# Three odd groups of router edges, done ahead of the loop over pairs of count blocks instead of behind it

## The chip, the cores and the metric

The kernel runs on one core of a Trainium2 chip. A core has five engines with a queue of instructions each: PE (TensorE, matrix products), DVE (VectorE), ACT (ScalarE), POOL (GpSimd) and SP (which here only issues DMAs). The metric is the device time of one execution in microseconds (us); lower is better. The profile is of one execution.

## The reference, cut to what matters

A graph layer and a linear attention layer are added to x, and on the result a router with attention over graph edges chooses two of four experts for each node:

```python
edge_index = jnp.stack([src, dst])
xn = _layernorm(x, axis=-1)
x = x + gnn(xn, edge_index, ...) + mix(xn[None], ...)[0]
x = x + ffn(_layernorm(x, axis=-1)[None], ..., L0_ffn_edge_index)[0]
...
# in ffn: 131072 router edges, softmax over the edges of each destination
e = jax.nn.leaky_relu(a_src[src] + a_dst[dst], negative_slope=0.2)
...
agg = jax.ops.segment_sum(msg, dst, num_segments=M)
```

The router's edges come unsorted. The kernel sorts them by destination: it works out, for each edge, its place in the sorted list, and writes the edge's source there.

## The kernel before

The kernel is a row of phases (`nc.Block`), each ended by a barrier of all engines. This case is about one phase, called the pair phase here. It has two tasks that share the engines.

**The neighbour sums.** For each of 25 pairs of node blocks (`NPAIR`), DVE builds one-hot rows (`onehots`, eight rounds a pair), PE multiplies them to counts in PSUM (`build`, sixteen steps a pair), ACT copies the counts to SBUF (`counts`), and one pair later PE multiplies the counts with the node features (`multiply`, 98 matmuls a pair), ACT and DVE add the two halves (`highs`, `sums`), and SP stores 128 KB twice (`store`).

**The places of the router's edges.** The 131072 edges make `NG` = 128 groups of eight columns of 128 edges. For a group, SP loads its destinations, spread to all partitions (`spread`, 256 KB); DVE builds five one-hot tiles (`place`); PE makes running counts (`prefix`); ACT copies them (`places`); PE looks up each edge's rank (`lookup`); DVE turns it into a place (`rank`, three instructions, the last writes `edge_place`); and POOL writes eight columns of sources to DRAM by those places (eight `scatter` instructions a group, `edge_place` counted by the semaphore `r["po"]`). POOL does the first `EARLY` = 96 groups in this phase. The last 32 groups' sources and places are copied by DVE at the phase's end (L1162, L1163, into the tile named attention), and POOL scatters these 256 columns in the next phase (L1309). The phase after that begins with gathers by the sorted list.

`steps` lays out the loop: a first few pairs written out, then a hardware loop of two pairs a turn, then one more step for the stages that lag by one pair (`multiply`, `highs`, `sums`, `store`). Each pair carries five groups, `PG` = 128 // 25 = 5, woven between the steps of the sums by `group_steps`; `lookup` and `rank` run one group behind `place` and `prefix`. 25 times 5 is 125, so three groups are left over. `group_rest` does them, on each engine behind everything of the loop:

```python
for t in range(NPAIR * PG, NG + max(lag for lag, _ in stages)):
    for lag, work in stages:
        if t - lag < NG:
            work(t - lag, (t - lag) % 2, (t - lag) // 2)
```

The order of the work on each engine is the order of the code. On SP a `spread` for group g waits until DVE has used the group two before it, and the queue of SP at the phase's start is: one store of a column of degrees to DRAM (L1066, 4 bytes a row, `deg_out`), then the spreads. DVE's first instructions of the phase wait for two small iotas of POOL, which `place` needs too.

Of the kernel before, what the change touches and what calls it, by code (L numbers as in the profile page):

```python
# [32 lines left out]
def hold(eng, sem, value):  # L33

    eng.wait_ge(sem, value)
    if not isinstance(value, int):
        eng.nop(nofuse=True)


def after(b, k):  # L40

    return not isinstance(b, int) or b >= k
# [47 lines left out]
def build(nc, x, src, dst, gnn_w, gnn_b, w_qkv, w_out, b_out, w_gat, att_src, att_dst, b_gat,  # L90
# [8 lines left out]
    DH = 64  # L99
    HM = INNER // DH  # L100
    NE, _, FF = w1.shape
    FT = FF // P
    HT = NE * FT
# [63 lines left out]
    with top:  # L167
# [26 lines left out]
        NG = RT // J  # L194
# [13 lines left out]
        with ExitStack() as st:  # L208
# [5 lines left out]
            work = sb(st, "work", [P, 7 * RT])  # L214
# [616 lines left out]
        NPAIR = (NB + 1) // 2  # L831
# [185 lines left out]
        with ExitStack() as st:  # L1017
# [26 lines left out]
            PG = NG // NPAIR  # L1044
            assert PG % 2 == 1

            def group_steps(stages, i):

                def body(b, q, m):
                    for lag, work in stages:  # L1050
                        c = i - lag
                        if after(b, 1) or c >= 0:
                            work(b * PG + c, (q + c) % 2, m * PG + (q * PG + c) // 2)
                return body

            def group_rest(stages):

                for t in range(NPAIR * PG, NG + max(lag for lag, _ in stages)):
                    for lag, work in stages:
                        if t - lag < NG:  # L1060
                            work(t - lag, (t - lag) % 2, (t - lag) // 2)

            @block.sync
            def _(sp):
                with nc.allow_non_contiguous_dma(reason="a column of degrees"):
                    sp.dma_start(ACC[:, D:D + 1].rearrange("(b p) c -> p b c", p=P), deg[:, :].unsqueeze(2)).then_inc(s["deg_out"], 16)  # L1066

                def store(m, q, h):
                    for j in range(2):
                        hold(sp, s["ns"], m * 2 + (j + 1))  # L1070
                        sp.dma_start(ACC[bass.ds((m * 2 + j) * P, P), 0:D], ns[:, j, :]).then_inc(ns_out[j], 16)


                def spread(g, q, m):
                    if after(g, 2):
                        hold(sp, r["oh2"], g * 5 - 5)
                    sp.dma_start(brl[:, q, :], RDL[bass.ds(g * (J * P), J * P)].partition_broadcast(P)).then_inc(br_in[q], 16)

                steps(sp, [*((0, group_steps([(0, spread)], i)) for i in range(PG)), (1, store)], NPAIR)
                group_rest([(0, spread)])  # L1080
                for j in range(2):
                    sp.wait_ge(ns_out[j], 16 * NPAIR)
                sp.wait_ge(s["deg_out"], 16)
# [13 lines left out]
            @block.vector  # L1097
            def _(dve):
                for q in range(2):
                    nc.vector.memset(ohh[:, q, :, :], 0.0).then_inc(s["hz"], 1)  # L1100
                dve.wait_ge(s["iota"], 2)
                dve.wait_ge(s["hz"], 2)
                TT, TS = nc.vector.tensor_tensor, nc.vector.tensor_scalar
                TS(before[:, :], upper[:, :], PLACE, None, ALU.mult).then_inc(r["mask"], 1)
                dve.wait_ge(r["mask"], 1)

                def onehots(g):
                    def body(m, q, h):
                        u = g % 2
                        if after(m, 1) or g >= 2:  # L1110
                            hold(dve, s["cnt_ps"], m * ROUNDS + 2 * (g - 1))
                        ids = lambda t, a, b: t[a:b, bass.ds(m, 1), g * 2 * G:(g + 1) * 2 * G, :].rearrange("p a b c -> p (a b) c")
                        one_hot(nc, ohl[:, u, :, :], ids(lot, 0, P), iol[:, :]).then_inc(s["oh"], 1)
                        for j in range(2):
                            a, b = j * SLOT, (j + 1) * SLOT
                            one_hot(nc, ohh[a:b, u, :, j * HB:(j + 1) * HB], ids(hit, a, b), iol[a:b, 0:HB]).then_inc(s["oh"], 1)
                    return body

                def sums(m, q, h):
                    for j in range(2):  # L1120
                        hold(dve, s["hs"], m * 2 + (j + 1))
                        if after(m, 1):
                            hold(dve, ns_out[j], m * 16)
                        nc.vector.scalar_tensor_tensor(out=ns[:, j, :], in0=pm[:, j, D:2 * D], scalar=1.0 / (UP * DOWN), in1=hs[:, j, :],  # L1124
                                                       op0=ALU.mult, op1=ALU.add).then_inc(s["ns"], 1)


                def place(g, q, m):
                    if after(g, 2):
                        hold(dve, r["po"], g - 1)  # L1130
                        hold(dve, r["pz"], g - 1)
                    hold(dve, br_in[q], m * 16 + 16)
                    low = loc[:, bass.ds(g * J, J), :]
                    one_hot(nc, dlo[:, q, :, :], low, iol[:, :]).then_inc(r["oh2"], 1)
                    one_hot(nc, dhi[:, q, :, :], hic[:, bass.ds(g * J, J), :], iol[:, 0:HB]).then_inc(r["oh2"], 1)
                    TT(same[:, q, :, :].rearrange("p n (w t) -> p n w t", t=2), low.unsqueeze(2).to_broadcast([P, J, P // 2, 2]),
                       brl[:, q, :].rearrange("p (n w t) -> p n w t", n=J, t=2), ALU.is_equal).then_inc(r["oh2"], 1)
                    TS(dlt[:, q, :], brl[:, q, :], pid[:, 0:1], None, ALU.is_equal).then_inc(r["oh2"], 1)
                    hold(dve, r["oh2"], g * 5 + 3)
                    TT(same[:, q, :, :], same[:, q, :, :], before[:, :].unsqueeze(1).to_broadcast([P, J, P]), ALU.mult).then_inc(r["oh2"], 1)  # L1140

                def rank(g, q, m):
                    hold(dve, r["pz"], g + 1)
                    TT(tz[:, q, :].rearrange("p (a b) -> p a b", a=J), dhi[:, q, :, 0:NB], pz[:, 0:J * NB].rearrange("p (a b) -> p a b", a=J), ALU.mult).then_inc(r["tz"], 1)
                    hold(dve, r["tz"], g + 1)
                    l = chain(dve, r["rk"], g, 1)
                    l(nc.vector.tensor_reduce(z[:, q, :], tz[:, q, :].rearrange("p (a b) -> p a b", a=J), AX, ALU.add))
                    TS(place_of[:, bass.ds(g * J, J)], z[:, q, :], 1.0 / PLACE, None, ALU.mult).then_inc(r["po"], 1)


                work, i = [(0, place), (1, rank)], 0
                stages = []
                for g in range(ROUNDS // 2):
                    stages.append((0, onehots(g)))
                    if i < PG and g >= (3 * i + 3) // 2:
                        stages.append((0, group_steps(work, i)))
                        i += 1
                assert i == PG
                steps(dve, [*stages, (1, sums)], NPAIR)
                group_rest(work)  # L1160
                dve.wait_ge(r["po"], NG)
                nc.vector.tensor_copy(late_src[:, :], sic[:, EARLY * J:RT])  # L1162
                nc.vector.tensor_copy(late_place[:, :], place_of[:, EARLY * J:RT])  # L1163

            @block.scalar
            def _(act):
# [23 lines left out]
                stages = []  # L1190
                for g in range(ROUNDS):
                    stages.append((0, counts(g)))
                    if g % 3 == 0 and g > 0:
                        stages.append((0, group_steps([(0, places)], g // 3 - 1)))
                steps(act, [*stages, (1, highs)], NPAIR)
                group_rest([(0, places)])

            @block.tensor
            def _(pe):
# [52 lines left out]
                stages = []  # L1252
                for g in range(ROUNDS):
                    stages += [(0, build(g)), (1, multiply(g))]
                    if g % 3 == 1 and g < ROUNDS - 1:
                        stages.append((0, group_steps([(1, lookup)], g // 3)))
                    if g % 3 == 0 and g > 0:
                        stages.append((0, group_steps([(0, prefix)], g // 3 - 1)))
                steps(pe, stages, NPAIR)
                group_rest([(1, lookup), (0, prefix)])  # L1260

# [566 lines left out]
```

## Time and profile before

| | before |
|---|---|
| median of 3 runs | 3144.83 us (3138.5 to 3150.74) |
| the profiled execution: time, span | 3145.99 us, 3143.9 us |
| busy in the span: PE, DVE, ACT, POOL | 2278.4 us, 1955.0 us, 926.7 us, 2093.0 us |
| mean granted TensorE clock | 0.848 of 2.4 GHz |

Busy time is an average over phases with different limits, so it does not say which engine a given phase waits for. The pair phase lies between 528 and 1675 us of the span, the next (the node phase) until 2027 us, and the last phase fills the rest. Times of rows below are us from the start of the span.

### The profile page before, as it was taken

Reading aid. Unit: us, or ns where it says so; the run is one execution under the profiler, and the core shown is the slowest. Engines: PE = TensorE matmul, PEld = TensorE weight load, DVE = VectorE, ACT = ScalarE, POOL = GpSimd, SP = SyncE. Lnnn points to the kernel's source line nnn. Section 1 sums busy time; section 2 is a strip of 40 time slices with the busy share of each in tenths; the row PEclk is TensorE's granted clock in tenths of the full one; section 3 lists DMA queues with packets and bytes.
Section 4 is the critical chain, followed back from the end, with each engine's and each line's share of the span. In section 5 each row is a group of like instructions: output and inputs, shape, how many; then the busy total and the mean of one; then the engine's idle time right before and its main releaser. Section 6 shows DMA issues by size and latency. Waiting matters only on the chain. (4 is left out here: it accounts for less than half of the span.)

```text
span 3143.9 us, 52152 instructions
## 1 busy us (share of the span) xinstructions
PE 2278.4 (72%) x16304; PEld 1727.5 (55%) x16304; DVE 1955.0 (62%) x4255; ACT 926.7 (29%) x1591; POOL 2093.0 (67%) x2094
## 2 busy tenths in 40 slices
PE   2888853788888888888884977067766677666773
PEld 1444442556555655556563867056655566555663
DVE  7778777988888888888863348023344433444335
ACT  1334302333333333333330122032233222332222
POOL 0124351777777777777775777677777777777774
PEclk7889855899999999999996995588888888888886
DMA  7502231111111111111115320311222222222222
GB/s 200 176 27 80 57 38 15 39 39 31 41 34 37 30 41 37 37 31 37 39 27 128 82 56 1 60 35 35 44 39 40 39 40 44 39 40 39 40 44 42
DMA packets 193513, 155.56 MB, mean 49 GB/s; under 512 B 95683, under 2 KB 167748, under 8 KB 193239
## 3 DMA queue, kind: packets, MB, share of 16 engines
q1 hardware_dynamic: 116407, 102.27, 12.6%
q0 software_dynamic: 67776, 43.36, 8.2%
q10 hardware_dynamic: 9216, 8.58, 0.9%
q8 instruction: 50, 0.82, 0.1%
q14 instruction: 64, 0.52, 0.1%
HBM read 121.90 MB, written 40.21 MB: 52 GB/s over the span
## 5 line engine op out<-in xcount | busy, mean ns | idle before, releaser
L1012 POOL DMA_INDIRECT router_src_sorted<-edge_src,edge_place x768 | 853.7, 1112 | 268.1 <-issue 247.8
L1623 POOL DMA_INDIRECT gather_rows<-router_table,gather_index x800 | 781.5, 977 | 244.8 <-issue 243.5
L1221 PE MATMUL ps_sums<-x_parts,counts 128*128 128x512 f16 x2450 | 632.2, 398 | 1.7 <-DVE sums L1124 1.7
L1654 PE MATMUL ps_hidden<-x1n_cols,w_sb 128*128 128x256 f32 (+1 forms) x1600 | 399.1, 414 | 302.9 <-ACT hidden L1690 296.9
L1654 PEld LDWEIGHTS ps_hidden<-x1n_cols,w_sb 128*128 128x128 f32 x1600 | 333.6, 214 | 364.5 <-ACT hidden L1690 305.9
L1172 ACT CAST counts<-ps_counts 128x800 f16<-128x800 f32 x400 | 329.3, 825 | 508.1 <-PE ps_counts L1209 507.2
L1221 PEld LDWEIGHTS ps_sums<-x_parts,counts 128*128 128x128 f16 x2450 | 313.8, 142 | 153.6 <-issue 32.0
L1741 DVE TENSOR_TENSOR slot_scores<-node_rows,slot_mask 128x328 f32<-128x328 f32 (+1 forms) x25 | 12.4, 497 | 590.6 <-DMA node_rows<-router_rows_sorted,router_starts 590.6
L1669 PE MATMUL ps_expert_out<-w_sb,hidden 128*128 128x256 f32 x1568 | 357.3, 381 | 0.0
L1209 PE MATMUL ps_counts<-high_onehot,low_onehot 128*128 128x100 bf16 x3200 | 225.7, 217 | 180.7 <-DVE high_onehot L62 177.6
L1669 PEld LDWEIGHTS ps_expert_out<-w_sb,hidden 128*128 128x128 f32 x1568 | 299.7, 191 | 51.0
L1012 POOL DMA_INDIRECT router_src_sorted<-attention x256 | 255.7, 999 | 104.2 <-issue 83.0
L1209 PEld LDWEIGHTS ps_counts<-high_onehot,low_onehot 128*128 128x128 bf16 x3200 | 183.1, 103 | 225.6 <-issue 169.0
L62 DVE TENSOR_TENSOR low_onehot<-src_low,low_ids 128x2048 bf16<-128x2048 bf16 x200 | 249.1, 1245 | 13.3 <-issue 2.5
L62 DVE TENSOR_TENSOR high_onehot<-src_high,low_ids 64x800 bf16<-64x800 bf16 x400 | 226.4, 566 | 6.3
L639 PE MATMUL ps_kv<-wkv_cols,work 128*128 128x512 f32 x392 | 194.0, 641 | 0.0
L1690 ACT ACTIVATE hidden<-ps_hidden,b_cols 128x256 f32<-128x256 f32 (+1 forms) x400 | 158.3, 474 | 117.8 <-PE ps_hidden L1654 117.5
L1698 ACT ACTIVATE node_rows<-slot_scores 128x328 f32<-128x328 f32 (+1 forms) x25 | 11.8, 471 | 490.4 <-DVE slot_scores L1746 490.4
L362 POOL COPY x_parts<-x_parts_stage 128x512 f16<-128x512 f16 x49 | 30.2, 616 | 151.0 <-ACT x_parts_stage L579 151.0
L1188 ACT ACTIVATE places<-ps_places 128x441 f16<-128x441 f32 x128 | 69.1, 540 | 208.3 <-PE ps_places L1235 208.3
L1235 PE MATMUL ps_places<-dst_high_onehot_s,dst_low_onehot_s 128*128 128x392 f16 (+7 forms) x1024 | 126.3, 266 | 0.0
L1235 PEld LDWEIGHTS ps_places<-dst_high_onehot_s,dst_low_onehot_s 128*128 128x128 f16 x1024 | 97.1, 100 | 51.1 <-issue 2.4
(301 smaller groups left out, 3663.9 us busy)
## 6 DMA issues: line engine op xcount, KB each, us to landing
dst_low_spread<-router_dst_low SPq DMA_DIRECT2D x128, 256.0 KB
gather_rows<-router_table,gather_index POOLq DMA_INDIRECT x800, 2.4
router_src_sorted<-edge_src,edge_place POOLq DMA_INDIRECT x768
router_rows_sorted<-gather_rows SPq DMA_DIRECT2D x50, 160.0 KB, 1.8
neighbour_sum<-sums SPq DMA_DIRECT2D x50, 128.0 KB, 2.9
xn_table<-x_rows SPq DMA_DIRECT2D x7, 896.0 KB
x_rows<-x_padded ACTq DMA_DIRECT2D x7, 896.0 KB, 13.7
neigh_rows<-neighbour_sum SPq DMA_DIRECT2D x49, 128.0 KB, 2.1
```

Of the source, the lines that this page charges most:

```text
L62: return nc.vector.tensor_tensor(out.rearrange("p n (w t) -> p n w t", t=2), ids.unsqueeze(2).to_broadcast([p, n, w // 2, 2]), iota.rearra ...
L639: mm = nc.tensor.matmul(pkv[:, q, half * INNER:(half + 1) * INNER], xc_[:, q, k * P:(k + 1) * P], wkv[:, k, half * INNER:(half + 1) * INNE ...
L1012: nc.gpsimd.indirect_dma_start(SL, bass.IndirectOffsetOnAxis(ap=at_, axis=0), what, None, bounds_check=CHUNKS * ROWS - 1, oob_is_err=False ...
L1172: nc.scalar.copy(at[:, q, g * G:(g + 1) * G, :].rearrange("p (k a) b -> p k (a b)", k=2), pb[:, g % 2, :, 0:G * HB]).then_inc(s["cnt_ok"], 1)
L1188: nc.scalar.activation(cp[:, q, :], pc[:, 0:(J + 1) * NB], ACT.Copy, scale=PLACE).then_inc(r["cp"], 1)
L1209: mm = nc.tensor.matmul(pb[:, g % 2, i // (G // 2), w:w + 2 * HB], ohl[:, u, c, :], ohh[:, u, c, :], start=True, stop=True)
L1221: mm = nc.tensor.matmul(pm[:, j, :], at[:, q, :, j * HB + k], xhl[:, k, :], start=k == 0, stop=k == NB - 1)
L1235: mm = nc.tensor.matmul(pc[:, (j + 1) * NB:(J + 1) * NB].rearrange("p (a b) -> p a b", b=NB), dlo[:, q, j, :], dhi[:, q, j:j + 1, 0:NB].to ...
L1623: nc.gpsimd.indirect_dma_start(row_buf[:, q, j, :], None, TAB, bass.IndirectOffsetOnAxis(ap=ix[:, c, j:j + 1], axis=0)).then_inc(got[q], 16)
L1654: mm = nc.tensor.matmul(phid[:, g % 4, (t % 2) * W * P:(t % 2) * W * P + n], w1s[:, k, t // FT, (t % FT) * P:(t % FT + 1) * P], XT[:, k, m ...
L1669: mm = nc.tensor.matmul(y_, hid[:, m % 2, e * FT + t, i * P:(i + 1) * P], w2s[:, e * FT + t, :], start=False, stop=t == FT - 1, skip_group ...
L1690: nc.scalar.activation(hid[:, m % 2, t, 0:n], phid[:, t // 2 % 4, (t % 2) * W * P:(t % 2) * W * P + n], ACT.Gelu, bias=b1c[:, t:t + 1]).th ...
```

## The change

The three odd groups become groups 0, 1 and 2, and run ahead of the loop, on each engine, by a new function `groups_ahead`; the loop's groups shift by `AHEAD` = 3, so that pair b carries groups 5b + 3 to 5b + 7. `group_rest` is left with the lagging stages of the last group alone, on DVE (`rank`) and PE (`lookup`); on SP and ACT it is dropped.

```diff
+            AHEAD = NG - NPAIR * PG
+            assert AHEAD % 2 == 1
+
             def group_steps(stages, i):
 
                 def body(b, q, m):
                     for lag, work in stages:
-                        c = i - lag
-                        if after(b, 1) or c >= 0:
-                            work(b * PG + c, (q + c) % 2, m * PG + (q * PG + c) // 2)
+                        c = i - lag + AHEAD
+                        assert c >= 0
+                        work(b * PG + c, (q + c) % 2, m * PG + (q * PG + c) // 2)
                 return body
 
+            def groups_ahead(stages):
+
+                for t in range(AHEAD):
+                    for lag, work in stages:
+                        if t - lag >= 0:
+                            work(t - lag, (t - lag) % 2, (t - lag) // 2)
+
             def group_rest(stages):
 
-                for t in range(NPAIR * PG, NG + max(lag for lag, _ in stages)):
+                for t in range(NG, NG + max(lag for lag, _ in stages)):
...
+                groups_ahead([(0, spread)])
                 steps(sp, [*((0, group_steps([(0, spread)], i)) for i in range(PG)), (1, store)], NPAIR)
-                group_rest([(0, spread)])
...
+                groups_ahead(work)
                 steps(dve, [*stages, (1, sums)], NPAIR)
                 group_rest(work)
...
+                groups_ahead([(0, places)])
                 steps(act, [*stages, (1, highs)], NPAIR)
-                group_rest([(0, places)])
...
+                groups_ahead([(1, lookup), (0, prefix)])
                 steps(pe, stages, NPAIR)
                 group_rest([(1, lookup), (0, prefix)])
```

On DVE, before, the phase begins with the mask `before`, two rounds of one-hots for the sums, and only then the first group's place (dst_low_onehot_s is the first of its five tiles):

```order
L1104 TENSOR_SCALAR before<-upper 128x128
L62 TENSOR_TENSOR low_onehot<-src_low,low_ids 128x2048
L62 TENSOR_TENSOR high_onehot<-src_high,low_ids 64x16x50 x2
L62 TENSOR_TENSOR low_onehot<-src_low,low_ids 128x2048
L62 TENSOR_TENSOR high_onehot<-src_high,low_ids 64x16x50 x2
L62 TENSOR_TENSOR dst_low_onehot_s<-edge_dst_low,low_ids 128x1024
L62 TENSOR_TENSOR dst_high_onehot_s<-edge_dst_high,low_ids 128x400
L1136 TENSOR_TENSOR same_low<-edge_dst_low,dst_low_spread 128x1024
L1138 TENSOR_SCALAR dst_low_onehot_cols<-dst_low_spread,partition_ids 128x1024
L1140 TENSOR_TENSOR same_low<-same_low,before 128x1024
```

On DVE in the changed kernel, at the same point (its lines are 11 further down), the mask is followed at once by the place of group 0:

```order
L1115 TENSOR_SCALAR before<-upper 128x128
L62 TENSOR_TENSOR dst_low_onehot_s<-edge_dst_low,low_ids 128x1024
L62 TENSOR_TENSOR dst_high_onehot_s<-edge_dst_high,low_ids 128x400
L1147 TENSOR_TENSOR same_low<-edge_dst_low,dst_low_spread 128x1024
L1149 TENSOR_SCALAR dst_low_onehot_cols<-dst_low_spread,partition_ids 128x1024
L1151 TENSOR_TENSOR same_low<-same_low,before 128x1024
```

Three places and two ranks now stand between the mask and the first one-hots of the sums, and nothing of the sums stands ahead of the first place.

On DVE, before, behind the loop stand the sums of the last pair, and then three places and four ranks, of which the first place and the first rank are shown:

```order
L1124 SCALAR_TENSOR_TENSOR sums<-ps_sums,sum_high 128x256 x2
L62 TENSOR_TENSOR dst_low_onehot_s<-edge_dst_low,low_ids 128x1024
L62 TENSOR_TENSOR dst_high_onehot_s<-edge_dst_high,low_ids 128x400
L1136 TENSOR_TENSOR same_low<-edge_dst_low,dst_low_spread 128x1024
L1138 TENSOR_SCALAR dst_low_onehot_cols<-dst_low_spread,partition_ids 128x1024
L1140 TENSOR_TENSOR same_low<-same_low,before 128x1024
L1144 TENSOR_TENSOR looked_up<-dst_high_onehot_s,ps_lookup 128x392
L1147 TENSOR_REDUCE rank_before<-looked_up 128x8
L1148 TENSOR_SCALAR edge_place<-rank_before 128x8
```

On DVE in the changed kernel only one rank and the two late copies follow the last sums:

```order
L1135 SCALAR_TENSOR_TENSOR sums<-ps_sums,sum_high 128x256 x2
L1155 TENSOR_TENSOR looked_up<-dst_high_onehot_s,ps_lookup 128x392
L1158 TENSOR_REDUCE rank_before<-looked_up 128x8
L1159 TENSOR_SCALAR edge_place<-rank_before 128x8
L1174 COPY attention<-edge_src 128x256
L1175 COPY attention<-edge_place 128x256
```

Three places and three ranks left the end of the phase; the fourth rank of before, that of the group in flight, is the one that stays. One more rank stands inside the first pair, which had four ranks and now has five.

## Rows read from the trace of the kernel before

**Rows 1.** The page's chain of work that ended last, shares of the span.
```profile
POOL 26%; issue 8%; DVE 1%; DMA 0%; ACT 0%; POOLq 0%; DVEq 0%
```

**Rows 2.** Busy time by stretch: start:end length, engines' busy us (count), PEclk, DMA share, GB/s.
```profile
600.00:1000.00 400.00, 341.40 (x3559) 240.26 (x3558) 346.13 (x599) 146.69 (x209) 309.62 (x280) 0.94 0.15 36
1980.00:2000.00 20.00, 0.00 (x0) 0.00 (x0) 0.00 (x0) 0.00 (x0) 15.13 (x17) 0.50 0.02 0
```

**Rows 3.** Timeline of POOL: start us, us, instruction [idle before it <-releaser].
```profile
552.54 1.33 POOL L1012 DMA_INDIRECT router_src_sorted<-edge_src,edge_place  x1 [16.91 <-DVE edge_place L1148]
...
1656.48 0.97 POOL L1012 DMA_INDIRECT router_src_sorted<-edge_src,edge_place  x1 [0.30 <-issue]
1678.68 0.97 POOL L1012 DMA_INDIRECT router_src_sorted<-attention  x1 [21.22 <-POOLq L158]
...
2016.47 0.97 POOL L1012 DMA_INDIRECT router_src_sorted<-attention  x1 [0.30 <-issue]
```

**Rows 4.** Timeline of DVE at the start of the pair phase.
```profile
535.93 1.22 DVE L62 TENSOR_TENSOR low_onehot<-src_low,low_ids 128x2048 bf16<-128x2048 bf16 x1
...
540.68 0.69 DVE L62 TENSOR_TENSOR dst_low_onehot_s<-edge_dst_low,low_ids 128x1024 f16<-128x1024 bf16 x1
...
551.50 0.17 DVE L1148 TENSOR_SCALAR edge_place<-rank_before 128x8 int32<-128x8 f32 x1
```

**Rows 5.** Timeline of SP's queue at the start of the pair phase.
```profile
528.11 0.39 SPq L1066 DMA_DIRECT2D neighbour_sum<-in_degree  x1
528.55 4.85 SPq L1077 DMA_DIRECT2D dst_low_spread<-router_dst_low  x2
```

**Rows 6.** Stretches as in the second group; the last number is what the DMAs moved.
```profile
528.00:534.00 6.00, 0.00 (x0) 0.00 (x0) 1.45 (x2) 0.00 (x0) 0.00 (x0) 0.52 0.91 4
534.00:540.00 6.00, 1.51 (x16) 1.30 (x16) 4.21 (x6) 0.82 (x2) 0.33 (x2) 0.50 0.51 48
540.00:541.00 1.00, 0.36 (x5) 0.37 (x6) 0.89 (x2) 0.74 (x2) 0.00 (x0) 0.50 0.62 238
```

**Rows 7.** DMA packets and issues, 528 to 541 us.
```profile
DMA packets 6704, 0.55 MB, mean 42 GB/s; under 512 B 6448, under 2 KB 6448, under 8 KB 6704
...
dst_low_spread<-router_dst_low SPq DMA_DIRECT2D x2, 256.0 KB
neighbour_sum<-in_degree SPq DMA_DIRECT2D x1, 25.0 KB
```

**Rows 8.** Timeline of DVE at the end of the pair phase.
```profile
1655.40 0.42 DVE L1124 SCALAR_TENSOR_TENSOR sums<-ps_sums,sum_high 128x256 f32<-128x256 f32 x1 [10.15 <-ACT sum_high L1181]
1660.61 0.69 DVE L62 TENSOR_TENSOR dst_low_onehot_s<-edge_dst_low,low_ids 128x1024 f16<-128x1024 bf16 x1 [4.79 <-DMA dst_low_spread<-router_dst_low]
...
1663.10 0.56 DVE L1144 TENSOR_TENSOR looked_up<-dst_high_onehot_s,ps_lookup 128x392 f32<-128x392 f16 x1
...
1664.49 0.69 DVE L62 TENSOR_TENSOR dst_low_onehot_s<-edge_dst_low,low_ids 128x1024 f16<-128x1024 bf16 x1
...
1668.37 0.69 DVE L62 TENSOR_TENSOR dst_low_onehot_s<-edge_dst_low,low_ids 128x1024 f16<-128x1024 bf16 x1
...
1672.93 0.56 DVE L1144 TENSOR_TENSOR looked_up<-dst_high_onehot_s,ps_lookup 128x392 f32<-128x392 f16 x1 [0.72 <-PE ps_lookup L1249]
...
1674.54 0.28 DVE L1163 COPY attention<-edge_place 128x256 int32<-128x256 int32 x1
```

**Rows 9.** Timeline of PE at the end of the pair phase.
```profile
1633.61 21.34 PE L1221 MATMUL ps_sums<-x_parts,counts 128*128 128x512 f16 x98 [1.71 <-DVE sums L1124]
...
1655.37 0.18 PE L1249 MATMUL ps_lookup<-dst_high_onehot_s,same_low 128*128 128x49 f16 x1
```

**Rows 10.** Timeline of SP's queue at the end of the pair phase.
```profile
1655.85 0.34 SPq L1071 DMA_DIRECT2D neighbour_sum<-sums  x1
1656.24 0.44 SPq L1077 DMA_DIRECT2D dst_low_spread<-router_dst_low  x1
```

**Rows 11.** DMA issues, 1655 to 1662 us: KB each, us from issue to landing.
```profile
neighbour_sum<-sums SPq DMA_DIRECT2D x1, 128.0 KB, 2.8
```

**Rows 12.** Waits, 530 to 1690 us: us in total, times, longest.
```profile
DVE dst_low_onehot_s L62 <- DMA dst_low_spread<-router_dst_low: 23.4, 24, 4.8
```

## The prediction

> **What bounds the kernel now.** I read the chain of work that ended last first: its shares add up to 36% of the span, so it reaches back to about 2027 us and no further [rows 1]. Up to there the bound has to be read phase by phase. In the node phase, just ahead of 2027 us, PE, DVE and ACT stand still while POOL goes on scattering [rows 2], and POOL's late scatters follow each other without a gap that another engine ended, from 1678.68 to 2017.44 us [rows 3]. So from the end of the pair phase on, the kernel is POOL's, and a shift of that end shifts the whole time by the same amount. The question is only when the pair phase ends.
>
> It ends with DVE: the second late copy is over at 1674.54 + 0.28 = 1674.82 us [rows 8], and the first instruction behind the barrier starts 3.9 us later [rows 3]. POOL had finished its 768 early scatters at 1657.45 us [rows 3], and SP its last store at about 1655.85 + 2.8 = 1658.65 us [rows 10, 11]. Inside the loop DVE and PE are both near full (346 and 341 of 400 us [rows 2]); DVE has the short gaps of a queue that hands work over, and a delay of its first instruction has nothing in the loop that would swallow it. I therefore carry a delay at the loop's start through to its end unchanged.
>
> **What the tail costs now, and what is left of it.** The last sums end at 1655.82 us [rows 8]. Behind them DVE waits 4.79 us for the spread of group 125, which SP issues only at 1656.24 us, behind its last store [rows 8, 10]; then come three places and four ranks. A place takes 1663.10 − 1660.61 = 2.49 us, a place with a rank 1664.49 − 1660.61 = 3.88 us, so a rank 1.39 us [rows 8]. The whole tail is 1674.82 − 1655.82 = 19.00 us.
>
> In the changed kernel, DVE has one rank and the two copies left. From the start of the last rank to the end of the copies it is 1674.82 − 1672.93 = 1.89 us [rows 8]. The lookup that this rank needs comes directly behind the 98 matmuls of the last pair on PE; before, the lookup at that same spot ended at 1655.55 us, ahead of the last sums' end [rows 9], so it costs nothing; uncovered, as for rank 127, it was 0.72 us [rows 8]. DVE would be done 1.89 us behind the sums, and now SP is last: its store lands 2.83 us behind them [rows 10, 11]. The tail shrinks from 19.00 to 2.83 us, by 16.17 us. Bounds: 17.1 us if the store lands before DVE is done, 14.6 us if it takes as long as the spread beside it did (1660.61 − 1656.24 = 4.37 us [rows 8, 10]).
>
> **What the head costs.** Four terms, all on DVE, which goes on from the mask into the loop.
>
> First, a wait that was covered. Before, DVE starts the phase at 535.93 us with one-hots for the sums and comes to group 0's place at 540.68 us [rows 4]. SP issued that group's spread at 528.55 us [rows 5], but behind the column of degrees, whose four-byte elements make nearly all of the 6448 small packets of this stretch [rows 7]. The DMAs move 4 GB/s until 534 us, that is 24 KB, or the column's 25 KB [rows 6, 7]. At 48 GB/s the spread's 262 KB (256.0 KB of 1024 bytes) take until about 539.5 us [rows 6, 7], and 238 of the two spreads' 524 KB move after 540 us. So the spread lands between 539.5 and 540.68 us. Place 0 cannot start at 535.93 us in the changed kernel, and the one-hots that covered the wait now stand behind it. Price 3.6 to 4.75 us; I take 4.75, since the bytes still moving after 540 us are nearer to that end.
>
> The Trainium skill has a rule that speaks against the change here (page "DMA: Bandwidth & Descriptors", section "Queues, rings and completion order"): on each DMA engine, descriptors are consumed in ring order. By that rule the spread stands behind the column whatever DVE does, and the trace agrees: 24 KB until 534 us, then the spreads. The same page's fit for a DMA on its own ("Anatomy of one DMA", 2.0 us plus bytes over 436 GB/s, there measured on GpSimd's path) would give 2.6 us as an estimate and land the spread at 531.2 us; the sum would then be 4.75 us smaller. The bytes above decide for the measured row.
>
> Second, three places and two ranks: 2.49 + 2 × 3.88 = 10.25 us. Rank 0 needs prefix, copy and lookup of group 0. At the end of before that took from 1668.37 (place 127) to 1672.93 us (rank 127), 4.56 us [rows 8]; places 0 and 1 together take 4.98 us and hide it; TensorE is granted 0.50 of its clock, 1.2 GHz, in the head [rows 6]. Without that cover it would cost what rank 127 waited, 0.72 us [rows 8].
>
> Third, place 2 needs the third spread, which SP issues when place 0 is done, 2.6 us after its start. With 4.37 us to land it is there 6.97 us after that start; DVE arrives after 2.49 + 3.88 = 6.37 us. A wait of 0 to 0.6 us; that spread runs alone, so I take 0.2.
>
> Fourth, pair 0 has one rank more (rank 2): 1.39 us. Later pairs have five places and five ranks as before, with the same relation of spread, place, prefix and lookup, so nothing else moves in the loop.
>
> Together 4.75 + 10.25 + 0.2 + 1.39 = 16.6 us, bounds 15.2 to 17.0. DVE's work as such has only changed its place; the head gets a DMA wait as long as the one that the tail loses.
>
> POOL gets its first places earlier: rank 0 ends at 540.68 + 4.98 + 1.39 = 547.05 us instead of 551.67 [rows 4], so its early scatters end near 1653 us, far from the phase's new end at about 1675. That is worth nothing, as `EARLY` stays 96.
>
> **The sum.** 16.6 − 16.2 = +0.4 us, bounds −1.9 and +2.4. Against the profiled execution's 3145.99 us that is 3146.4 us. That execution lies 1.2 us above the median, 3144.83 us, so I forecast 3145.2, or 3145 us. The runs shown spread by 12 us, and 0.5% (15.7 us) is about what a measurement of this kernel can tell from no change.
>
> **The rivals.** *The spread is there in time.* If it lands 4.37 us after its issue, as the one at the tail did, it is in SBUF at 532.9 us, ahead of the mask, and the first term vanishes: −4.35 us, 3140.5 us. For it: no row shows DVE waiting for this spread. Against it: the bytes [rows 6]. This is also what the skill's fit would give.
>
> *The loop gets slower.* DVE waits for a spread at the first place of nearly each pair, 23.4 − 4.8 = 18.6 us over 23 pairs, 0.8 us each [rows 12], since SP issues it behind the previous pair's stores. If the shift by three groups made each of these waits 0.65 us longer, 25 pairs would give +16.3 us, 3161 us; it decides for slower from 0.63 us a pair. For it: the slack there is already gone. Against it: SP's rows in the loop stay five spreads and two stores a pair.
>
> *The head is hidden and the loop tightens.* With the three groups of lead, the waits of DVE for spreads could vanish (18.6 us), for −18 us, 3127 us. For it: places run ahead of what POOL needs. Against it: a spread still waits for the group two before it, so the lead gives it no earlier issue.
>
> **How the numbers follow.** The forecast has 0.74, the spread in time 0.14, the slower loop 0.06, the tighter loop 0.06. The first two lie within 0.5%: same 0.88, faster 0.06, slower 0.06. The range takes the first two cases, 3140.5 to 3147.6 us (3145.2 + 2.4), and the spread of the runs of about 6 us to either side: 3135 to 3153 us.
>
> **What would show it.** In the changed kernel's profile: DVE idle for 3.6 to 4.8 us ahead of its first place, put down to the spread's DMA; the first one-hots of the sums near 551 us; POOL's first scatter near 548 us and its last early one near 1652; the last sums' end near 1672.4 us, with the late scatters' start within 3 us of 1678.68. A first one-hot at 546 us would mean that the spread was there; last sums' end later than 1675 or earlier than 1668 would mean that the loop itself has changed, and then the forecast is wrong. It would also be wrong if something I take to be finished, such as POOL's scatters, ended the phase.

## The result and the profile after

The changed kernel takes 3181.33 us (median of 4 runs, 3172.5 to 3183.55), the kernel before took 3146.22 us in the same session (median of 4): ratio 1.0111, 95% interval 1.0093 to 1.0129, so 35 us slower. Its profiled execution took 3180.76 us, with a span of 3178.7 us, 34.8 us more than before. The forecast, 3145 us with a range up to 3153, missed.

First the views in which nothing changed but the place in time. The chain that ended last has the same shares as in [rows 1]:

```profile
POOL 26%; issue 8%; DVE 1%; DMA 0%; ACT 0%; POOLq 0%; DVEq 0%
```

POOL's timeline, which answers to [rows 3], bounds the pair phase:

```profile
550.99 1.26 POOL L1012 DMA_INDIRECT router_src_sorted<-edge_src,edge_place  x1 [12.10 <-DVE edge_place L1159]
...
1645.33 1.05 POOL L1012 DMA_INDIRECT router_src_sorted<-edge_src,edge_place  x1 [0.30 <-issue]
1716.15 0.97 POOL L1012 DMA_INDIRECT router_src_sorted<-attention  x1 [69.77 <-POOLq L158]
```

The early scatters start sooner and are done sooner, and POOL then stands idle for 69.77 us instead of 21.22. SP's first issue of the phase came at 528.11 us before [rows 5] and comes at 531.28 us now (below), an offset of earlier phases. From there to the first late scatter it was 1678.68 − 528.11 = 1150.57 us and is 1716.15 − 531.28 = 1184.87 us: +34.3 us. The whole slowdown lies in the pair phase.

Its head, on DVE (answers to [rows 4]):

```profile
538.93 0.23 DVE L1115 TENSOR_SCALAR before<-upper 128x128 f16<-128x128 f32 x1 [5.83 <-POOL partition_ids L1099]
543.80 0.69 DVE L62 TENSOR_TENSOR dst_low_onehot_s<-edge_dst_low,low_ids 128x1024 f16<-128x1024 bf16 x1 [4.65 <-DMA dst_low_spread<-router_dst_low]
...
549.95 0.17 DVE L1159 TENSOR_SCALAR edge_place<-rank_before 128x8 int32<-128x8 f32 x1
...
553.91 1.23 DVE L62 TENSOR_TENSOR low_onehot<-src_low,low_ids 128x2048 bf16<-128x2048 bf16 x1
```

The wait for the first spread is there, 4.65 us, and the first one-hots of the sums stand 553.91 − 531.28 = 22.63 us behind SP's first issue; before it was 535.93 − 528.11 = 7.82 us.

Its tail, on DVE (answers to [rows 8]):

```profile
1709.74 0.42 DVE L1135 SCALAR_TENSOR_TENSOR sums<-ps_sums,sum_high 128x256 f32<-128x256 f32 x1 [10.15 <-ACT sum_high L1193]
...
1711.26 0.17 DVE L1159 TENSOR_SCALAR edge_place<-rank_before 128x8 int32<-128x8 f32 x1
...
1711.67 0.29 DVE L1175 COPY attention<-edge_place 128x256 int32<-128x256 int32 x1
```

Behind the last sums (1710.16 us) DVE has 1.80 us left. From those sums to POOL's first late scatter it was 1678.68 − 1655.82 = 22.86 us [rows 3, 8] and is 1716.15 − 1710.16 = 5.99 us: 16.87 us come back.

Head and tail nearly cancel, as forecast. The loss is between them. SP's stores mark the turns of the hardware loop (two pairs to a turn). First after, then before; each window holds ten turns between its last two rows:

```profile
531.28 0.39 SPq L1077 DMA_DIRECT2D neighbour_sum<-in_degree  x1
...
634.20 0.83 SPq L1082 DMA_DIRECT2D neighbour_sum<-sums  x2
...
721.48 1.04 SPq L1082 DMA_DIRECT2D neighbour_sum<-sums  x2
...
1644.29 1.03 SPq L1082 DMA_DIRECT2D neighbour_sum<-sums  x2
```

```profile
701.17 1.07 SPq L1071 DMA_DIRECT2D neighbour_sum<-sums  x2
...
1589.66 1.03 SPq L1071 DMA_DIRECT2D neighbour_sum<-sums  x2
```

Ten turns took 888.49 us and now take 922.81 us: +34.3 us, 3.4 us a turn, and that is all of it. It is not the clock: in the stretch that answers to [rows 2] it is granted at a mean of 0.94 as before, near its higher level of 2.4 GHz, while DVE does 9 us and PE 8 us less of work in the 400 us.

```profile
600.00:1000.00 400.00, 333.12 (x3493) 234.84 (x3491) 337.14 (x584) 143.96 (x205) 308.86 (x282) 0.94 0.15 36
```

Where in a turn? DVE behind the sums at the end of a turn, where its loop branches back. After, then before:

```profile
1042.65 0.76 DVE L1135 SCALAR_TENSOR_TENSOR sums<-ps_sums,sum_high 128x256 f32<-128x256 f32 x2 [2.07 <-ACT sum_high L1193]
1047.14 1.22 DVE L62 TENSOR_TENSOR low_onehot<-src_low,low_ids 128x2048 bf16<-128x2048 bf16 x1 [3.74 <-issue]
```

```profile
1011.82 0.76 DVE L1124 SCALAR_TENSOR_TENSOR sums<-ps_sums,sum_high 128x256 f32<-128x256 f32 x2 [2.00 <-ACT sum_high L1181]
1012.82 1.23 DVE L62 TENSOR_TENSOR low_onehot<-src_low,low_ids 128x2048 bf16<-128x2048 bf16 x1 [0.23 <-issue]
```

The waits of the phase say the same for all turns (us in total, times, longest); after, then before:

```profile
DVE low_onehot L62 <- issue: 39.6, 10, 4.8
DVE dst_low_onehot_s L62 <- DMA dst_low_spread<-router_dst_low: 15.8, 13, 4.7
```

```profile
DVE low_onehot L62 <- issue: 2.5, 10, 0.3
```

"Issue" means that no semaphore that the profile shows held DVE. Ten times, once a turn, it stood some 4 us without being told to wait. Since it comes to the next spread that much later, it waits less for it (15.8 us in place of 23.4 [rows 12]).

What it waits for is in the DMA view of one turn (packets, MB, share). After (999.1 to 1091.3 us), then before (968.5 to 1057 us):

```profile
q8 instruction: 9, 0.15, 0.7%
q14 instruction: 6, 0.05, 0.2%
```

```profile
q14 instruction: 1, 0.01, 0.0%
```

These queues bring instructions. Before, a turn of the loop ran almost wholly on code that the engines held; now 15 packets of code are fetched in the turn, of 8 KB on q14 and 16 KB on q8. Over the whole execution, after, then before:

```profile
q8 instruction: 140, 2.29, 0.3%
q14 instruction: 114, 0.93, 0.1%
```

```profile
q8 instruction: 50, 0.82, 0.1%
q14 instruction: 64, 0.52, 0.1%
```

That is 90 and 50 more, nine and five for each of ten turns. In the 4.5 us around the branch (1043 to 1047.5 us) there is

```profile
q14 instruction: 2, 0.02, 1.7%
```

and in the same place before, none.

### The profile page after: what moved, and what is told of

Same layout as the page of the kernel before. It is cut to its first block and busy times, and to the rows that moved or that the text cites. A ratio compares the mean times of both kernels' runs of the same rounds, so it can differ in the third digit from the quotient of the medians.

```text
span 3178.7 us, 52186 instructions
## 1 busy us (share of the span) xinstructions
PE 2279.4 (72%) x16304; PEld 1728.6 (54%) x16304; DVE 1954.9 (62%) x4255; ACT 926.0 (29%) x1591; POOL 2079.2 (65%) x2094
## 5 line engine op out<-in xcount | busy, mean ns | idle before, releaser
L1012 POOL DMA_INDIRECT router_src_sorted<-edge_src,edge_place x768 | 842.3, 1097 | 265.2 <-issue 249.7
L62 DVE TENSOR_TENSOR low_onehot<-src_low,low_ids 128x2048 bf16<-128x2048 bf16 x200 | 249.1, 1245 | 50.3 <-issue 39.6
L639 PEld LDWEIGHTS ps_kv<-wkv_cols,work 128*128 128x128 f32 x392 | 79.5, 214 | 83.2 <-issue 83.2
```

The lines of the kernel that those rows point to most:

```text
L62: return nc.vector.tensor_tensor(out.rearrange("p n (w t) -> p n w t", t=2), ids.unsqueeze(2).to_broadcast([p, n, w // 2, 2]), iota.rearra ...
L639: mm = nc.tensor.matmul(pkv[:, q, half * INNER:(half + 1) * INNER], xc_[:, q, k * P:(k + 1) * P], wkv[:, k, half * INNER:(half + 1) * INNE ...
L1012: nc.gpsimd.indirect_dma_start(SL, bass.IndirectOffsetOnAxis(ap=at_, axis=0), what, None, bounds_check=CHUNKS * ROWS - 1, oob_is_err=False ...
```

## The theories

**Code place.** By this theory the order of the work is not what costs. The three groups ahead of the loop are 28 more instructions on DVE and 204 more on PE (a matmul counted as two) ahead of their loops, so that the bodies, 343 and 1750 instructions in the built program, unchanged in length, start elsewhere within the blocks (one packet each) in which code is fetched. At the new place each would touch one block more than the engine holds, and each backward branch would find its target gone. Open at first: whether DVE's fetches cost the 34 us, or PE's.

**Rival.** The loop's own new order (groups shifted by three, the two buffers of a group exchanged) makes it slower, and the fetches are hidden.

Padding tells them apart: waits on a semaphore that has long been signalled do no work; they take up code, and a little time, and can put a body back without touching the order, or move it in the kernel before.

## Experiments

### One body at a time, both, and the kernel before moved

Two waits are built into one instruction. On VectorE, with N = 200 in the first run and in the third:

```
  nc.vector.memset(ohh[:, q, :, :], 0.0).then_inc(s["hz"], 1)
+ for _ in range(N):
+     dve.wait_ge(s["hz"], 1)
  dve.wait_ge(s["iota"], 2)
```

On TensorE, with 104 in the second and the third:

```
  def _(pe):
+     for _ in range(104):
+         pe.wait_ge(s["hz"], 1)
```

> The changed kernel with 200 waits on a semaphore that has long been signalled put ahead of the pair phase's first VectorE work (two waits make one instruction, so 100 instructions), in the time in which VectorE waits for POOL's iota anyway. VectorE's loop body of 343 instructions then starts 128 instructions behind its place in the kernel before, where it stood 28 behind it. Nothing else is changed. Theory code place, VectorE's part: the 34 us come from VectorE fetching its loop body again at each backward branch, since at the new place it touches one block of code more than the engine keeps: 3147 us (3143 to 3151), the idle time ahead of low_onehot put down to issue back from 39.6 to some 2.5 us, a turn of the loop back from 92.1 to 88.6 us, q14's instruction packets in a turn from 6 to 1, q8's 9 stay. Theory code place, TensorE's part: 3181 us, q8's 9 packets a turn are what counts. Rival, the loop's own new order: 3181 us whatever q14 does.

> The changed kernel with 104 such waits (52 instructions) put ahead of TensorE's first work of the pair phase, so that its loop body of 1750 instructions starts 256 instructions behind its place in the kernel before, where it stood 204 behind it. Theory code place, VectorE's part: 3181 us; q8's instruction packets fall from 9 a turn to 0, and the time stays. Theory code place, TensorE's part: 3147 us. Rival, the loop's own new order: 3181 us.

> Both paddings of the changed kernel together: both loop bodies stand in their blocks of code as in the kernel before, the order of work is that of the change. Code place, either part: 3146 us (3142 to 3150), 0 q8 and 1 q14 packets a turn, a turn of 88.6 us. The loop's own new order: 3181 us, a turn of 92.1 us.

The fourth has the same lines in the kernel before, with 56 and 408:

> The kernel before, its order untouched, with 28 instructions of padding on VectorE and 204 on TensorE at the same points, so that both loop bodies start where they start in the changed kernel. The padding is 56 and 408 waits on a semaphore that has been signalled; both engines wait there anyway. Code place: 3180 us (3176 to 3186), 9 q8 and 6 q14 packets a turn, a turn of 92.1 us. The loop's own new order: 3146 us and 88.6 us a turn.

With them belong two later runs: 256 waits in place of 200 on VectorE in the changed kernel, and the kernel before with VectorE's 56 alone.

> As the first run, with 128 instructions of padding on VectorE (256 waits) instead of 100, so the loop body moves by one whole block of 8 KB and stands in its blocks as in the changed kernel. Code place: the loop is as slow as in the changed kernel, a turn of 92.1 us, 6 q14 packets a turn, some 39 us of issue ahead of low_onehot; the time is 33 to 37 us above the kernel before of the same call, plus at most 1 us for the 28 instructions more. Rival, the padding helps by itself (it delays VectorE's start past the spread's landing, or changes how the engines stand to each other in the loop): the time is that of the kernel before within 6 us, as with 100 instructions.

> The kernel before, its order untouched, with 28 instructions of padding on VectorE alone (56 waits ahead of the wait for POOL's iota), so that VectorE's loop body starts where it starts in the changed kernel; TensorE's stays. Code place, VectorE's part: 30 to 37 us above the kernel before (3174 to 3182), a turn of 92.1 us, 6 q14 and no q8 packets a turn. That the run with both bodies moved lay 48 us above is then 35 us of the loop and some 10 us of TensorE's 204 instructions of padding. If TensorE's place is needed too, or the new order: no change.

Measured (ratio to the kernel before in the same session; place of DVE's body: instructions behind that in the kernel before; ten turns: from SP's stores as above; issue: total of DVE's waits ahead of `low_onehot`; packets of one turn):

| kernel | us | ratio, 95% interval | DVE's place | ten turns, us | issue, us | q14 | q8 |
|---|---|---|---|---|---|---|---|
| before | 3146.22 | 1 | 0 | 888.5 | 2.5 | 1 | 0 |
| changed | 3181.33 | 1.0111 (1.0093 to 1.0129) | +28 | 922.8 | 39.6 | 6 | 9 |
| changed, DVE padded by 100 | 3137.76 | 0.9999 (0.998 to 1.0017) | +128 | 888.7 | 2.2 | 1 | 9 |
| changed, PE padded by 52 | 3174.48 | 1.0096 (1.0063 to 1.0129) | +28 | 921.0 | 39.0 | 6 | 0 |
| changed, both padded | 3139.38 | 0.9997 (0.998 to 1.0015) | +128 | 887.3 | 2.2 | 1 | 0 |
| before, both moved | 3189.16 | 1.0152 (1.0119 to 1.0186) | +28 | 922.6 | 39.4 | 6 | 9 |
| changed, DVE padded by 128 | 3168.56 | 1.0105 (1.0083 to 1.0128) | +156 | 922.5 | 39.0 | 6 | 9 |
| before, DVE moved by 28 | 3174.75 | 1.0119 (1.01 to 1.0137) | +28 | 922.8 | 39.1 | 6 | 0 |

The times fall into two clusters, and DVE's place alone decides between them. The 100 instructions of padding cost no time where they stand: in the first run DVE comes to its mask 11.23 us behind SP's first issue in place of 7.65, and of the 4.65 us of wait for the first spread 1.06 are left. The waits of the changed kernel with DVE padded by 100, its q8 packets still 9 a turn:

```profile
DVE low_onehot L62 <- issue: 2.2, 10, 0.3
```

and of the kernel before with 28 instructions ahead of DVE's loop, its order untouched:

```profile
DVE low_onehot L62 <- issue: 39.1, 10, 4.4
DVE dst_low_onehot_s L62 <- DMA dst_low_spread<-router_dst_low: 16.4, 14, 4.6
```

So the rival falls both ways: the new order with the old place is as fast as before, the old order with the new place as slow as the change. That padding helps by itself falls with 128 instead of 100: 28 instructions more and the loss is back whole. TensorE's place moves the nine q8 packets on and off and nothing else; 9 packets of 16 KB a turn cost no time that these runs can show.

The run with both moved lay 9 us above its forecast of 3180. The time of its 408 waits on PE was not covered: PE's first matmul of the phase comes 548.45 − 525.17 = 23.28 us behind SP's first issue, in place of 536.10 − 525.41 = 10.69 us in the run with VectorE's 56 alone, and DVE waits for it once:

```profile
DVE low_onehot L62 <- PE ps_counts L1214: 9.4, 1, 9.4
```

### The sum without the loop, and the head's wait

If the loop's loss is code alone, padding out of the way of the pair phase should leave the forecast's +0.4 us. 100 increments of an unused semaphore went a phase earlier:

```
  TT, TS = nc.vector.tensor_tensor, nc.vector.tensor_scalar
+ for _ in range(100):
+     dve.sem_inc(s["pad"], 1)
  dve.wait_ge(s["iota"], 1)
```

> The changed kernel with the 100 instructions of padding on VectorE (increments of a semaphore that nobody waits for) in the phase ahead of the pair phase, where VectorE waits some 13 us for POOL. The loop body stands in its blocks as in the first run, the pair phase's head is untouched. Code place: a turn of 88.6 us, 1 q14 packet, the time that of the kernel before within 6 us, and the wait for the first spread at the head back at 4.6 us (0.2 us in the first and third run, whose padding took the time of that wait). The sum of the prediction without the loop, +0.4 us, is then seen in one trace. If padding in the pair phase is what helped: 34 us above the kernel before.

Then, on top, the column of degrees behind the first two spreads in SP's program:

```
- sp.dma_start(ACC[:, D:D + 1]..., deg[:, :].unsqueeze(2)).then_inc(s["deg_out"], 16)
  ...
  groups_ahead([(0, spread)])
+ sp.dma_start(ACC[:, D:D + 1]..., deg[:, :].unsqueeze(2)).then_inc(s["deg_out"], 16)
```

> As the run with the padding a phase earlier, and SP issues the column of degrees behind the first two spreads instead of ahead of them. If the head's wait comes from the column standing ahead of the spread in SP's queue, the wait at VectorE's first place falls from 4.6 to 0 to 1 us, VectorE's first one-hots come 3.6 to 4.6 us sooner after SP's first issue, and the time falls by 4 us against that run, which the times alone will hardly show. If the spread is slow by itself: the wait stays at 4.6 us.

The first: 3153.49 us, ratio 1.0032 (1.0019 to 1.0046); ten turns in 888.4 us, 1 q14 packet. My "within 6 us" missed by 4: the cover for the padding was not there. DVE's first instruction of that earlier phase shows it,

```profile
419.48 0.10 DVE L897 MEMSET ones_nb<- 128x49 f32 x1 [22.36 <-issue]
```

where it was 13.19 us of idle in the changed kernel. There SP and POOL, too, begin that phase only at 418.91 and 418.93 us, and DVE at 419.19: nearly all of the 13.19 us lies ahead of the phase, and the padding stands behind that. The phase became 9.1 us longer (121.49 us from SP's first issue to that of the pair phase, in place of 112.37). From there on the forecast holds: SP's first issue at 531.26 us, the first late scatter at 1680.56, 1149.3 us in place of the kernel before's 1150.6, so −1.3 us where +0.4 was forecast, with bounds of −1.9 and +2.4. Its head:

```profile
543.13 0.69 DVE L62 TENSOR_TENSOR dst_low_onehot_s<-edge_dst_low,low_ids 128x1024 f16<-128x1024 bf16 x1 [4.17 <-DMA dst_low_spread<-router_dst_low]
...
553.24 1.23 DVE L62 TENSOR_TENSOR low_onehot<-src_low,low_ids 128x2048 bf16<-128x2048 bf16 x1
```

The second: 3151.1 us, 1.0044 (1.0027 to 1.0061), no difference to the first that its times show. Its head (SP's first issue at 529.16 us):

```profile
537.72 0.69 DVE L62 TENSOR_TENSOR dst_low_onehot_s<-edge_dst_low,low_ids 128x1024 f16<-128x1024 bf16 x1
...
547.83 1.23 DVE L62 TENSOR_TENSOR low_onehot<-src_low,low_ids 128x2048 bf16<-128x2048 bf16 x1
...
555.41 0.69 DVE L62 TENSOR_TENSOR dst_low_onehot_s<-edge_dst_low,low_ids 128x1024 f16<-128x1024 bf16 x1 [2.93 <-DMA dst_low_spread<-router_dst_low]
```

The wait of 4.17 us is gone, the first one-hots come 18.67 us behind SP's first issue in place of 21.98. So the column in front of the spread was the cause of that wait. But now the column stands ahead of the next spread, where DVE waits 2.93 us; the first stores come 100.6 us behind SP's first issue in place of 101.1. The expected 4 us were 0.5: the wait had moved, which I had not priced.

### What the change makes room for

POOL's 69.77 us of idle time, 17.43 us with both bodies padded, invite more early scatters. Two groups more, `EARLY, J = 98, 8`, in the last kernel and, as a control, in the kernel before:

> As the run with the column behind the spreads, and EARLY 98 instead of 96: POOL scatters the places of two more groups, 16 scatters of about 1.27 us, behind its early ones, where it idles for about 17 us until the barrier, and 16 fewer behind the barrier, where its work follows without a gap. Expected: the pair phase then ends with POOL, 5 to 9 us later than VectorE would end it, and the late part is 20.4 us shorter: 10 to 16 us below that run, 12 to 22 us below the kernel before, so faster than both kernels. If the late scatters were not what bounds the phase behind the barrier: no change or 5 to 9 us slower.

> The kernel before with EARLY 98 instead of 96 and nothing else. The places of groups 96 and 97 come behind its loop, at some 1660 us; POOL would scatter them from about 1658 to 1678 us, and the phase would end with POOL at some 1690 us instead of 1678.7: 11 to 14 us later, with 20.4 us less behind it. Expected: 4 to 10 us below the kernel before. So the change itself would add little to this step; if it is the change that makes room for it, the time is that of the kernel before or above.

The first: 3140.18 us, 0.9998 (0.9985 to 1.0011), 11 us below the kernel that it was built on, as expected there, but the 12 to 22 us below the kernel before missed: the 9 us of exposed padding, which were not in my sum, are most of what is missing. The second: 3137.24 us, 0.9981 (0.9967 to 0.9995), 6 us below, as expected. So about half of this step is to be had without the change. POOL in the kernel before with 98:

```profile
1674.11 0.97 POOL L1012 DMA_INDIRECT router_src_sorted<-edge_src,edge_place  x1 [0.30 <-issue]
1688.62 0.97 POOL L1012 DMA_INDIRECT router_src_sorted<-attention  x1 [13.55 <-POOLq L158]
```

Now POOL ends the phase, 13.55 us pass from its last early scatter to its first late one, and the phase is 14.2 us longer (1688.62 − 523.89 = 1164.73 us). Behind it, the late scatters take 2005.17 − 1688.62 = 316.55 us from the first start to the last, in place of 2016.47 − 1678.68 = 337.79 us [rows 3].

Last, what the others point to, together: the change, `EARLY` 98, the column stored a phase earlier (where SP waits for the degrees), and 86 instructions of padding, 43 behind DVE's last work of the earlier phase and 43 in its wait for POOL's iota:

```
  sp.dma_start(eb[:, :], ...).then_inc(s["chk_in"], 16)
+ sp.wait_ge(s["masked"], 1)
+ sp.dma_start(ACC[:, D:D + 1]..., deg[:, :].unsqueeze(2)).then_inc(s["deg_out"], 16)
+ sp.wait_ge(s["deg_out"], 16)
...
  link(nc.vector.tensor_copy(slow[0:1, 0:1], bad[0:1, 3:4]))
+ for _ in range(86):
+     dve.wait_ge(s["badr"], 1)
...
+ for _ in range(86):
+     dve.wait_ge(s["hz"], 1)
  dve.wait_ge(s["iota"], 2)
```

> A version meant to be faster than both kernels: the change, the column of degrees stored a phase earlier (so it stands ahead of no spread), EARLY 98, and 86 instructions of padding on VectorE, half behind its last work of the phase before, half in the wait for POOL's iota, 4 us each, where it waits anyway. Expected: a turn of 88.6 us with 1 q14 packet, no wait of more than 1 us for the first four spreads, first one-hots 17 to 19 us behind the phase's start (22.6 in the changed kernel), the phase ended by POOL some 14 us behind its last early scatter; 3127 to 3135 us, 10 to 18 us below the kernel before. If the padding is exposed after all: 3137 to 3141 us, as with EARLY 98 alone.

3125.11 us, 2 us under the expected range; 0.9958 (0.9942 to 0.9974): 13 us below the kernel before by the ratio, faster than both kernels. DVE's body stands 28 + 86 = 114 instructions behind its place in the kernel before. Ten turns took 887.3 us, with 1 q14 packet a turn, the first one-hots come 539.42 − 520.74 = 18.7 us behind the phase's start, and there is no wait for a spread longer than 2.2 us:

```profile
DVE dst_low_onehot_s L62 <- DMA dst_low_spread<-router_dst_low: 23.3, 22, 2.2
```

```profile
1663.30 0.97 POOL L1018 DMA_INDIRECT router_src_sorted<-edge_src,edge_place  x1 [0.30 <-issue]
1678.22 0.97 POOL L1018 DMA_INDIRECT router_src_sorted<-attention  x1 [13.95 <-POOLq L158]
```

The phase before it took 112.39 us from SP's first issue there, as in the kernel before (112.36): the padding is covered. From the pair phase's start to POOL's last late scatter it is 1994.92 − 520.74 = 1474.2 us, in place of 1488.4 us in the kernel before and 1481.3 us there with `EARLY` 98 alone. So in these three profiled executions, with its code in place and the column out of the way, the change adds about as much as `EARLY` 98 gives by itself.

## Why the prediction was wrong

**The bound: held.** The pair phase's end shifts the whole time: +34.3 us there, +34.8 us of span.

**The head: held.** Forecast 15.2 us until the first one-hots (4.75 + 10.25 + 0.2), measured 22.63 − 7.82 = 14.8 us; the spread's wait 4.65 us against 4.75, no wait for the third spread against 0.2. With the rank of pair 0, 16.6 us were forecast; the first stores came 16.8 us later (102.92 us behind SP's first issue against 86.15), 15.0 in the run with the padding a phase earlier. POOL's first scatter came 4.7 us sooner behind SP's first issue, forecast 4.6. That the column was the cause was argued then and is shown now; the rival in which the spread is there in time falls with that wait.

**The tail: held.** Forecast −16.2 us, measured −16.9. One term in it was too large: SP's last store was taken to land 2.83 us behind the last sums. It was issued at 1710.19 us and landed after 1.9 us, at 1712.1 us, beside DVE's last copy (1711.96 us).

**The loop: here it failed.** The step is "Later pairs have five places and five ranks as before, with the same relation of spread, place, prefix and lookup, so nothing else moves in the loop". The order in the loop indeed costs nothing, as the run with both bodies padded shows (0.9997). "I therefore carry a delay at the loop's start through to its end unchanged" held too: with the padding a phase earlier the stores come 15.0 us later than before at the first and 14.7 us later at the end of the ten turns. But the sum put the loop itself at nothing, and a term was missing that no order of work contains: the place of the loop's code. Its price is 34.3 us in ten turns, and the sum 16.8 − 16.9 + 34.3 = +34.2 us is the measured +34.3.

**The rival of a slower loop** had the sign and the place and 0.06 of the chance, with the wrong mechanism: longer waits for spreads, worth 16.3 us. They became shorter (15.8 us in place of 23.4).

The sign that the prediction named, last sums later than 1675 us, came in at 1710.16 us; it located the failure but could not name it. What could have named it ahead stood in the profile before: 64 packets on q14 and 50 on q8 in a whole execution, one in a turn of this loop, for bodies of 343 and 1750 instructions. They ran on held code, with no evidence of how much room was left, and the change put 28 and 204 instructions ahead of them.

The Trainium skill has the rule (page "Runtime: NRT & Kernel Launch", section "Instruction fetch mechanics"): an engine keeps a small window of code, and a taken branch whose target is outside it stalls until the target has been fetched. The trace agrees, with 3.74 us of issue at such a branch and 5 packets more a turn on DVE. The same section gives the window as two pages of 16 KiB (256 instructions) for most engines. Here DVE's packets are 8 KB (50 more of them, 0.41 MB, in the execution), and the places +114 and +128 are fast while +28 and +156 are slow. These two slow places lie 128 apart. Were the blocks 256 instructions long, a body of 343 would touch one block more from only 86 neighbouring places of each 256, so not from both. The measurement decides: it speaks for 128 instructions to a block on DVE.

Left open: how many blocks DVE holds. With blocks of 128 the body touches three or four of them, and the slow places show five packets a turn more than the one that every kernel shows. Four held blocks, with one fetched ahead, would give that; no run here separates it from other ways to five. Not tried: shortening the body.

## What to carry to other kernels

Code put ahead of a hardware loop moves the loop's body, and a body near the size that an engine holds can tip from running on held code to fetching itself anew in every turn. Ahead of such a change count the instruction packets of one turn, and behind it look first at idle time put down to issue at the branch; if it is there, pad in a covered wait and compare before blaming the order. Price a padding too: 100 instructions on DVE took 9 us where nothing covered them.

## What the runs showed of the hardware

- DVE stood 3.7 to 4.8 us at each backward branch for which its code was fetched anew (five packets of 8 KB a turn), and 0.3 us at most where it was not; PE's nine fetches of 16 KB a turn cost nothing that could be measured (ten turns 888.7 us with them, 887.3 without); it fits that PE waits there for DVE's one-hots anyway (4.83 us behind one such branch in the kernel before).
- A semaphore instruction on DVE took some 91 ns in a row of 100 (9.1 us), and 408 waits (204 instructions) on PE put its first matmul of the phase 12.6 us later (23.28 us behind SP's first issue in place of 10.69).
- Some 14 us pass between POOL's last early scatter and its first one behind the barrier (13.55, 13.95 and 14.16 us), where DVE's last copy is followed by its first instruction behind the barrier after 3.64 us. So the last scatters of a phase cost more here than their own time.
